# Image attention by whole image pairs, with K and V in 64x64 products, and the experts' weights split in mixing

## The chip, the cores and the metric

The program runs on one core of a Trainium2 chip. The metric is the device time of one execution in microseconds (us). Lower is better.

## What is computed

64 images of 64 channels and 64x64 pixels become 256 tokens each. A window is 4x4 pixels. The mean of a window gives the query, its 16 pixels give keys and values, and there are 8 heads of 8 channels:

```python
reduce_feats = x.mean((3, 5)).reshape(b, c, hw).transpose(0, 2, 1)
unf = x.transpose(0, 1, 2, 4, 3, 5).reshape(b, c, hw, n).transpose(0, 2, 3, 1)
q = _ln(reduce_feats, ln_q_w, ln_q_b) @ Wq.T
kv = _ln(unf, ln_kv_w, ln_kv_b) @ Wkv.T
attn = jax.nn.softmax(jnp.einsum('bhpd,bhpnd->bhpn', q * scale, k), axis=-1)
aggre = jnp.einsum('bhpn,bhpnd->bhpd', attn, v)
return reduce_feats + aggre @ proj_w.T + proj_b
```

With 128 text tokens for each sample (byte embedding, convolutions and wave packets) these make 384 tokens, which go through a linear-attention block and then a layer of 16 experts of which each token takes two.

## The kernel before

The program has five stages, each in a block of its own with a barrier behind it: `constants` (folding of weights), `text`, `windows` (the image attention), `mixing` and `experts`. Inside a stage the order on each engine is written out by hand, and engines meet only through semaphores. `windows` is what the change rewrites.

Channels of two images (samples) lie on the 128 partitions. `windows` before goes in 64 groups of 2048 pixels, half an image pair each. A group has four chunks of 512 pixels. The body for group g does three things on each engine: keys and scores of g (`cur`), statistics and query of g+1 (`nxt`), and values and output of g-1 (`prev`, `out`).

- TensorE: `p_kv` gets K (L779) or V (L815) of a chunk with a block-diagonal 128x128 matrix for both samples. `p_mean` (L784), `p_score` (L792) and `p_sq` (L829) are sets of four 32-column products with `tile_position=(0, 32 * k)`, one for each chunk. `p_w` (L801) spreads the softmax weights of the 16 sample-heads over 128 channels. A 32-bit product shows as two records in the trace. The small `p_q` products (L808, L821, L824, L834) make the centred mean, its variance, the query and the output.
- VectorE: `qk` (L922, K times query), `wv` (L951, V times weights), the sums over a window (`gather`, L912), the softmax rows (`score`, `top`, `below`, `total`, `inv`), `var` and its clamp (L962, L966), tokens (L941).
- ScalarE: `squares`, copies of `p_w` to `w_wide` (L854), `ex`, log and exponential for `rstd` (L893, L898), `w_hi` (L883), `qs` (L888).
- POOL: a tree of additions over the pixels of a window (L982 to L994), `ex_rstd`, `q_norm`, `weight`, and `w_parts` (L1012).

Each score row is held twice, 32 rows for 16 sample-heads. After the rounding of `w_hi` to half precision, the upper copy holds the high part and the lower one the rest, so that one product with 32 rows adds both:

```python
A(w_hi[:, :], weight[:, :], ACT.Copy, scale=K("low_rows"))
G.tensor_tensor(w_parts[:, u % 2, :], weight[:, :], w_hi[:, :], ALU.subtract)
mm(p_w[:, :], spread(c), w_parts[:, uv % 2, :], start=True, stop=True)
```

`constants` also loads the experts' w1 and w2 (2 MB), copies them to half precision on ScalarE (L340) and makes their low parts on VectorE (L329). `text` has four buffers `xs` loaded at its end (L661). `mixing` runs 40 steps, each for one image pair at several depths.

## Time and profile before

| | us |
|---|---|
| Median of three runs | 2135.14 (2134.54 to 2137.39) |
| The profiled execution's own time | 2133.25 |
| Its span in the profile | 2131.5 |
| TensorE busy | 1851.0 (87%) |
| VectorE busy | 1668.5 (78%) |
| ScalarE busy | 1279.9 (60%) |
| POOL busy | 1194.2 (56%) |

Busy shares are means over stages that have different limits. The stages begin at about 28 us (text), 282 us (windows), 1101 us (mixing) and 1660 us (experts). In the rows below DVE is VectorE, ACT is ScalarE, PE is TensorE and PEld its loading of weights. A number in square brackets is idle time of the engine just before the row, with what ended it. In tables by stretch the columns are the stretch, its length, then for PE, PEld, DVE, ACT and POOL the busy us with the number of instructions, the granted share of TensorE's clock, the share of DMA and GB/s.

### The profile page before, as it was taken

What the parts mean: (1) busy time and instruction counts of PE and PEld (TensorE: products, weight loads), DVE (VectorE), ACT (ScalarE), POOL (GpSimd) and SP (SyncE); (2) the same over time, 40 slices, a digit from 0 to 9 for tenths busy, and PEclk for the clock granted to TensorE, in tenths of its full rate; (3) what the DMA queues carried; (4) which work ended last, traced back from release to release, by engine and by line L of the source; (5) the groups of instructions that cost most, each with busy time, mean ns of one, the idle gap of its engine ahead of it and who ended that gap; (6) DMA issues with size and microseconds to landing.
All of it is one profiled execution on the core that took longest, in us unless ns stands there. A gap on an engine that the chain in (4) does not pass through costs nothing. (4 is left out here: it accounts for less than half of the span.)

```text
span 2131.5 us, 42907 instructions
## 1 busy us (share of the span) xinstructions
PE 1851.0 (87%) x10986; PEld 1138.9 (53%) x10987; DVE 1668.5 (78%) x4910; ACT 1279.9 (60%) x2317; POOL 1194.2 (56%) x1420
## 2 busy tenths in 40 slices
PE   3888779999999999999967898988883799999997
PEld 2555533333333333333325676666662677777776
DVE  5999959999999999999963777777873555555554
ACT  2888857767677777767646766666651334434433
POOL 0000047677677767777720466666667466666666
PEclk9888879999999999999989999999985899999999
DMA  8656502222222222222200000000001222222221
GB/s 185 134 127 140 146 20 80 79 86 91 79 79 98 79 79 82 95 79 79 79 0 1 13 28 31 28 29 27 27 32 35 63 64 54 67 67 65 67 58 29
DMA packets 122220, 143.80 MB, mean 67 GB/s; under 512 B 16974, under 2 KB 103873, under 8 KB 113808
## 3 DMA queue, kind: packets, MB, share of 16 engines
q1 hardware_dynamic: 105744, 123.37, 21.0%
q0 software_dynamic: 16384, 19.37, 2.9%
q8 instruction: 37, 0.61, 0.1%
q14 instruction: 55, 0.45, 0.1%
HBM read 101.73 MB, written 45.09 MB: 69 GB/s over the span
## 5 line engine op out<-in xcount | busy, mean ns | idle before, releaser
L1731 POOL DMA_INDIRECT out_h<-y,x_rows x320 | 314.8, 984 | 159.2 <-issue 98.6
L982 POOL TENSOR_TENSOR tree<-xs 128x1024 f32<-128x1024 f32 x64 | 164.9, 2577 | 252.8 <-POOLq L79 252.8
L815 PE MATMUL p_kv<-xs,wv 128*128 128x512 f32 x512 | 261.6, 592 | 0.0
L1676 ACT ACTIVATE act<-p_h 128x512 f32<-128x512 f32 x160 | 95.6, 597 | 268.3 <-PE p_h L1636 268.3
L1479 POOL DMA_INDIRECT pages<-rows,place_i x192 | 194.9, 1015 | 67.5 <-issue 66.9
L779 PE MATMUL p_kv<-xs,wk 128*128 128x512 f32 x512 | 232.3, 597 | 0.0
L1658 PE MATMUL p_y<-w,hid_t 128*128 x1280 | 182.6, 284 | 30.8 <-issue 22.0
L1708 DVE SCALAR_TENSOR_TENSOR hid<-p_h,x_rows,act 128x128 f32<-128x128 f32 x640 | 180.1, 344 | 37.3 <-ACT act L1676 31.7
L854 ACT ACTIVATE w_wide<-p_w 128x512 f32<-128x512 f32 x256 | 152.2, 594 | 69.7 <-PE p_w L801 61.4
L1658 PEld LDWEIGHTS p_y<-w,hid_t 128*128 128x128 f32 x1280 | 154.9, 189 | 62.5 <-issue 62.1
L1636 PE MATMUL p_h<-w,xt 128*128 x1280 | 168.9, 273 | 7.0 <-DVE hid L1708 6.0
L922 DVE TENSOR_TENSOR qk<-p_kv,qs 128x512 f32<-128x512 f32 x256 | 165.2, 682 | 10.1 <-PE p_kv L779 2.7
L951 DVE TENSOR_TENSOR wv_prod<-p_kv,w_wide 128x512 f32<-128x512 f32 x256 | 168.7, 683 | 0.0
L998 POOL TENSOR_TENSOR ex_rstd<-ex,rstd 128x512 f32<-128x512 f32 x64 | 81.6, 1274 | 154.1 <-ACT ex L868 154.1
L912 DVE TENSOR_REDUCE agg<-wv_prod 128x32 f32<-128x512 f32 x256 | 166.1, 670 | 2.3
L779 PEld LDWEIGHTS p_kv<-xs,wk 128*128 128x128 f32 x512 | 92.8, 192 | 93.5 <-issue 63.1
L1702 DVE COPY xt<-p_x 128x256 f16<-128x256 f16 x160 | 46.6, 291 | 119.3 <-PE p_x L1643 118.1
L1636 PEld LDWEIGHTS p_h<-w,xt 128*128 128x128 f16 x1280 | 124.0, 97 | 28.4 <-issue 11.1
L849 ACT ACTIVATE squares<-xs 128x2048 f32<-128x2048 f32 x64 | 127.1, 1986 | 0.0
L801 PE MATMUL p_w<-w_parts,h 128*128 128x512 f16 x256 | 98.4, 384 | 19.6 <-ACT w_wide L854 16.1
L1012 POOL TENSOR_TENSOR w_parts<-weight,w_hi 128x512 f16<-128x512 f32 x64 | 74.0, 1156 | 58.4 <-ACT w_hi L883 58.4
L1649 PE MATMUL p_ht<-f,hid 128*128 128x128 f32 x640 | 98.4, 276 | 0.5 <-DVE hid L1708 0.5
(287 smaller groups left out, 4527.0 us busy)
## 6 DMA issues: line engine op xcount, KB each, us to landing
xs<-in_x SPq DMA_DIRECT2D x64, 1024.0 KB, 5.0
pages<-pad SPq DMA_DIRECT2D x16, 1320.0 KB, 9.3
x_rows<-pages SPq DMA_DIRECT2D x160, 132.0 KB, 2.2
out_h<-y,x_rows POOLq DMA_INDIRECT x320, 2.1
ids<-in_ids SPq DMA_DIRECT2D x16, 256.0 KB, 5.2
pos<-in_pos SPq DMA_DIRECT2D x16, 256.0 KB, 3.4
pages<-rows,place_i POOLq DMA_INDIRECT x192, 2.3
raw<-in_w SPq DMA_DIRECT2D x4, 512.0 KB, 12.1
```

Source lines behind the costliest of these rows:

```text
L779: mm(p_kv[c % 3][:, :], n.wk[:, :], window_order(xs[:, u, px[c]]), start=True, stop=True).then_inc(s["k_ready"], 1)
L815: mm(p_kv[(c + 1) % 3][:, :], n.wv[:, :], window_order(xs[:, uv, px[c]]), start=True, stop=True).then_inc(s["v_ready"], 1)
L854: A(w_wide[:, c % 2, :], p_w[:, :], ACT.Copy).then_inc(s["wide_copied"], 1)
L912: V.tensor_reduce(chunk_windows(agg[:, :], c), wv[:, c % 2, :].rearrange("p (col row k) -> p col row k", col=16, row=2), X, ALU.add).then_ ...
L922: V.tensor_tensor(qk[:, c, :].rearrange("p (col row k) -> p col row k", col=16, row=2), p_kv[c % 3][:, :].rearrange("p (col row k) -> p co ...
L951: V.tensor_tensor(wv[:, c % 2, :], p_kv[(c + 1) % 3][:, :], w_wide[:, c % 2, :], ALU.mult).then_inc(s["wv_done"], 1)
L982: G.tensor_tensor(tree1[:, :].rearrange("p (y rowx) -> p y rowx", y=8), xs[:, un, :].rearrange("p (y h rowx) -> p y h rowx", h=2, rowx=128 ...
L1479: G.indirect_dma_start(out=n.pages, out_offset=bass.IndirectOffsetOnAxis(ap=place_i[:, (u - 8) % 4, r:r + 1], axis=0), in_=rows[:, (u - 8) ...
L1636: last = mm(p_h[v][:, 2 * P * je:2 * P * je + 2 * P], xt[:, v, je // 2, :], n.w12[:, bass.ds(e, 1), part, :, :].rearrange("p o w h -> p (o ...
L1658: last = mm(p_y[:, P * (je // 2):P * (je // 2) + P], hid_t[:, v, je, :], n.w[:, bass.ds(e * C + W_AT["w3"][0], C)].unsqueeze(1).broadcast_ ...
L1708: last = V.scalar_tensor_tensor(hid[:, v, je, :], by_expert(p_h[v])[:, je, 1, :], rows[:, u, je // 2, at:at + 1].bitcast(FP32), act1[:, v, ...
L1731: nc.gpsimd.indirect_dma_start(out=out_rows, out_offset=bass.IndirectOffsetOnAxis(ap=rows[:, uo, j, ROW_NO:ROW_NO + 1], axis=0), in_=y[:, ...
```

## The change

`windows` now takes a whole pair, 4096 pixels, in a step, so there are 32 steps. A step has four parts p. Each holds chunk p of the upper half of both images and chunk p of the lower half (`par`).

- `project` makes K or V of a part in four products of 64x64, one for each half and sample, at the four quarters of the array. The result has the two halves on the partitions and the two samples side by side, 1024 columns in two banks. `p_kv` has two such buffers instead of three of one bank.
- `p_stat` holds mean, squares and scores in turn. Its 128 rows are 4 parts x 2 samples x 2 halves x 8 heads, each once. Each is a sum of two sets of four products.
- `spread` takes `w_hi` and `w_lo` apart, for each sample: four half-precision products of 32 rows, into 1024 columns of `p_w`, of which there is one.
- The projection and the centring are four 64-column products of 128 columns each, the other two query products have 256 columns.
- `qk`, `wv` and the sums have 1024 columns and come four times a step. The operations on score rows keep 512 columns and come once a step.
- The order on every engine is new. `pe.sem_inc(s["fill_go"], 1)` ahead of each set of four raises a semaphore for which nothing waits.
- The experts' weights are loaded when mixing starts; steps 4 and 5 of mixing make the high parts on ScalarE, steps 5 and 6 the low parts on VectorE. `packet` of text lies in the fourth image buffer, whose pair is loaded when `windows` starts.

```diff
-                    dve.wait_ge(w12_high, which + 1)
-                    nc.vector.scalar_tensor_tensor(n.w12[:, :, 1, which, :], raw[:, which, :].rearrange("p (e j) -> p e j", e=E_N), W_SCALE,
-                                                   n.w12[:, :, 0, which, :], ALU.mult, ALU.subtract)
-                    act.wait_ge(w12_in[which], 32)
-                    nc.scalar.activation(n.w12[:, :, 0, which, :], raw[:, which, :].rearrange("p (e j) -> p e j", e=E_N), ACT.Copy,
-                                         scale=W_SCALE).then_inc(w12_high, 1)
...
-def load_group(engine, n, u, i):
-    x_dram = n.in_x.rearrange("(q b) c (h n) -> q (b c) h n", b=2, h=2)
-    engine.dma_start(n.xs[:, u, :], x_dram[2 * i + u // 2, :, u % 2, :]).then_inc(n.x_in[u], 16)
+def load_pair(engine, n, u, i):
+    x_dram = n.in_x.rearrange("(q b) c n -> q (b c) n", b=2)
+    engine.dma_start(n.xs[:, u, :], x_dram[4 * i + u]).then_inc(n.x_in[u], 16)
...
+                    def project(p_out, matrix, slot, p, ready):
+                        pe.sem_inc(s["fill_go"], 1)
+                        for par in range(2):
+                            for smp in range(2):
+                                rows = slice(C * smp, C * smp + C)
+                                last = mm(p_out[C * par:C * par + C, CHUNK * smp:CHUNK * smp + CHUNK], matrix[rows, rows],
+                                          window_order(xs[rows, slot, chunk(p, par)]), start=True, stop=True, tile_position=(C * smp, C * par))
+                        last.then_inc(s[ready], 1)
+                    def spread(p):
+                        rows = slice(32 * p, 32 * p + 32)
+                        wait(pe, s["wide_copied"], 4 * (g - 1) + p)
+                        for smp in range(2):
+                            for part in (w_hi, w_lo):
+                                last = mm(p_w[:, CHUNK * smp:CHUNK * smp + CHUNK], spread16[rows, P * smp:P * smp + P], part[rows, :],
+                                          start=part is w_hi, stop=part is w_lo, tile_position=(32 * p, 0))
+                        last.then_inc(s["wide_ready"], 1)
+                    if prev:
+                        pe.wait_ge(s["parts_done"], g)
+                        spread(0)
...
-                        for c in range(CH):
-                            if c < 3:
-                                wait(pe, s["wv_done"], 4 * (g - 2) + (3, 4, 2)[c])
-                            else:
-                                pe.wait_ge(s["qk_done"], 4 * g + 1)
-                            mm(p_kv[c % 3][:, :], n.wk[:, :], window_order(xs[:, u, px[c]]), start=True, stop=True).then_inc(s["k_ready"], 1)
+                        for p in (2, 3):
+                            pe.wait_ge(s["qk_done"], 4 * g + p - 1)
+                            project(p_kv[p % 2], n.wk, u, p, "k_ready")
+                    if prev:
+                        if cur:
+                            pe.wait_ge(s["qk_done"], 4 * g + 3)
+                        else:
+                            pe.wait_ge(s["wv_done"], 4 * (g - 2) + 3)
+                        project(p_kv[0], n.wv, uv, 0, "v_ready")
+                        spread(1)
...
+                    if prev:
+                        spread(3)
+                    if nxt:
+                        square_sums(1)
                         if prev:
+                            pe.wait_ge(s["wv_done"], 4 * (g - 1) + 3)
+                        elif cur:
+                            pe.wait_ge(s["qk_done"], 4 * g + 3)
+                        project(p_kv[0], n.wk, un, 0, "k_ready")
+                        pe.wait_ge(s["q_normed"], g + 2)
+                        mm(p_q[:, first_cols], n.wq[:, :], q_norm[:, :], start=True, stop=True).then_inc(s["q_ready"], 1)
                         if prev:
+                            pe.wait_ge(s["wv_done"], 4 * (g - 1) + 4)
+                        elif cur:
+                            pe.wait_ge(s["qk_done"], 4 * g + 4)
+                        project(p_kv[1], n.wk, un, 1, "k_ready")
...
+                        act.wait_ge(s["var_clamped"], g + 2)
+                        wait(act, s["rstd_done"], g + 1)
+                        A(var[:, :], var[:, :], ACT.Ln, bias=K("eps")).then_inc(s["var_logged"], 1)
+                        act.wait_ge(s["var_logged"], g + 2)
+                        wait(act, s["ex_rstd_done"], g + 1)
+                        wait(act, s["scored"], g + 1)
+                        A(rstd[:, :], var[:, :], ACT.Exp, scale=-0.5).then_inc(s["rstd_done"], 1)
                     if cur:
                         act.wait_ge(s["weight_done"], g + 1)
                         wait(act, s["parts_done"], g)
-                        A(w_hi[:, :], weight[:, :], ACT.Copy, scale=K("low_rows")).then_inc(s["hi_done"], 1)
-                    if nxt:
-                        act.wait_ge(s["q_ready"], g + 2)
-                        wait(act, s["qk_done"], 4 * g)
-                        A(qs[:, un % 2, :], p_q[:, query_cols], ACT.Identity, bias=n.bq[:, :]).then_inc(s["q_copied"], 1)
-                    if nxt:
-                        act.wait_ge(s["var_clamped"], g + 2)
-                        wait(act, s["rstd_done"], g + 1)
-                        A(var_log[:, :], var_pos[:, :], ACT.Ln, bias=K("eps")).then_inc(s["var_logged"], 1)
-                        act.wait_ge(s["var_logged"], g + 2)
-                        wait(act, s["ex_rstd_done"], g)
-                        wait(act, s["scored"], g)
-                        A(rstd[:, un % 2, :], var_log[:, :], ACT.Exp, scale=-0.5).then_inc(s["rstd_done"], 1)
+                        wait(act, s["wide_ready"], 4 * g)
+                        A(w_hi[:, :], weight[:, :], ACT.Copy).then_inc(s["hi_done"], 1)
...
-                        dve.wait_ge(s["sq_ready"], g + 2)
-                        wait(dve, s["var_clamped"], g + 1)
-                        V.tensor_tensor(var[:, :], p_sq[:, :], mean_sq[:, :], ALU.subtract).then_inc(s["var_done"], 1)
+                        dve.wait_ge(s["sq_ready"], 2 * g + 4)
+                        wait(dve, s["rstd_done"], g + 1)
+                        V.tensor_tensor(var[:, :], p_stat[:, :], mean_sq[:, :], ALU.subtract).then_inc(s["var_done"], 1)
+                    if prev:
+                        weighted(3)
+                    if nxt:
                         dve.wait_ge(s["var_done"], g + 2)
-                        wait(dve, s["var_logged"], g + 1)
-                        V.tensor_scalar(var_pos[:, :], var[:, :], 0.0, None, ALU.max).then_inc(s["var_clamped"], 1)
+                        V.tensor_scalar(var[:, :], var[:, :], 0.0, None, ALU.max).then_inc(s["var_clamped"], 1)
+                    if prev:
+                        gather(3)
...
-                        wait(pool, s["wide_ready"], 4 * (g - 1))
-                        G.tensor_tensor(w_parts[:, u % 2, :], weight[:, :], w_hi[:, :], ALU.subtract).then_inc(s["parts_done"], 1)
+                        wait(pool, s["wide_ready"], 4 * g)
+                        G.tensor_tensor(w_lo[:, :], weight[:, :], w_hi[:, :], ALU.subtract).then_inc(s["parts_done"], 1)
...
+                    if isinstance(j, int) and W12_AT <= j < W12_AT + 2:
+                        which = j - W12_AT
+                        act.wait_ge(w12_in[which], 32)
+                        A(n.w12[:, :, 0, which, :], raw[:, which, :].rearrange("p (e j) -> p e j", e=E_N), ACT.Copy, scale=W_SCALE).then_inc(w12_high, 1)
...
+                    if isinstance(j, int) and W12_AT < j <= W12_AT + 2:
+                        which = j - W12_AT - 1
+                        dve.wait_ge(w12_high, which + 1)
+                        V.scalar_tensor_tensor(n.w12[:, :, 1, which, :], raw[:, which, :].rearrange("p (e j) -> p e j", e=E_N), W_SCALE,
+                                               n.w12[:, :, 0, which, :], ALU.mult, ALU.subtract)
```

The order of TensorE in the middle of the image stage, before: from the last K product of a group to its first value product (`p_w` is the spread of weights, `waits` are the semaphores).

```order
L779 MATMUL p_kv<-xs,wk 128x512 [waits qk_done]
L781 ISA
L74 REGISTER_ALU [waits x_in1]
L784 MATMUL p_mean<-xs,f 32x512 [waits mean_sq_done]
L784 MATMUL p_mean<-xs,f 32x512 x3
L789 REGISTER_ALU
L792 MATMUL p_score<-qk,f 32x512 [waits scored,qk_done]
L792 MATMUL p_score<-qk,f 32x512 x3
L74 ISA [waits parts_done]
L801 MATMUL p_w<-w_parts,h 128x512 [waits wide_copied]
```

The same place of the change: from K's part 1 at the end of a step over the first spread and the projection to the first value set of the next.

```order
L743 MATMUL p_kv<-xs,wk 64x512 x3
L753 MATMUL p_w<-w_hi,h 128x512 [waits wide_copied,parts_done]
L753 MATMUL p_w<-w_lo,h 128x512
L753 MATMUL p_w<-w_hi,h 128x512
L753 MATMUL p_w<-w_lo,h 128x512
L767 MATMUL p_q<-agg,w 64x128 [waits out_biased,q_copied,reduced]
L767 MATMUL p_q<-agg,w 64x128 x3
L743 MATMUL p_kv<-xs,wk 64x512 [waits qk_done]
L743 MATMUL p_kv<-xs,wk 64x512 x3
L743 MATMUL p_kv<-xs,wk 64x512 [waits qk_done]
L743 MATMUL p_kv<-xs,wk 64x512 x3
L743 MATMUL p_kv<-xs,wv 64x512 [waits qk_done]
```

The first wait for `parts_done` stood behind all four K products, the mean and the score. It now stands ahead of K's parts 2 and 3.

ScalarE at the end of a group, before.

```order
L883 ACTIVATE w_hi<-weight,f 128x512 [waits parts_done,weight_done]
L888 ACTIVATE qs<-p_q,bq 128x128 [waits qk_done,q_ready]
L893 ACTIVATE var_log<-var_pos,f 128x512 [waits rstd_done,var_clamped]
L898 ACTIVATE rstd<-var_log 128x512 [waits scored,ex_rstd_done,var_logged]
L849 ACTIVATE squares<-xs 128x2048 [waits sq_ready,x_in0]
```

ScalarE at the end of a step of the change (`score<-score` is the log of the variance, which shares the buffer of the scores).

```order
L870 ACTIVATE w_wide<-p_w 128x1024 [waits wv_done,wide_ready]
L914 ACTIVATE qs<-p_q,bq 128x256 [waits qk_done,q_ready]
L917 ACTIVATE score<-score,f 128x512 [waits rstd_done,var_clamped]
L922 ACTIVATE rstd<-score 128x512 [waits scored,ex_rstd_done,var_logged]
L927 ACTIVATE w_hi<-weight 128x512 [waits wide_ready,parts_done,weight_done]
```

`w_hi` moved from ahead of `qs` and the log to behind the exponential.

## Rows read from the trace of the kernel before

**Rows 1.** Busy time by stretch; name, length, then busy us (count) by engine, granted clock, DMA

```profile
500.00:700.00 200.00, 195.58 (x835) 74.15 (x835) 195.82 (x322) 141.39 (x258) 141.94 (x130) 1.00 0.25 84
```

**Rows 2.** Timeline of TensorE, one group: start, length, engine, line, operation

```profile
606.16 1.07 PE L784 MATMUL p_mean<-xs,f 128*32 128x512 f32 x8
607.05 1.04 PE L792 MATMUL p_score<-qk,f 128*32 128x512 f32 x8
608.03 0.39 PE L801 MATMUL p_w<-w_parts,h 128*128 128x512 f16 x1
608.26 0.44 PE L808 MATMUL p_q<-agg,w 128*128 128x128 f32 x2
...
613.75 1.08 PE L829 MATMUL p_sq<-squares,f 128*32 128x512 f32 x8
...
615.09 3.60 PE L779 MATMUL p_kv<-xs,wk 128*128 128x512 f32 x8
```

**Rows 3.** Timeline of VectorE, the end of the same group

```profile
613.74 1.27 DVE L951 TENSOR_TENSOR wv_prod<-p_kv,w_wide 128x512 f32<-128x512 f32 x2
614.96 0.69 DVE L962 TENSOR_TENSOR var<-p_sq,mean_sq 128x512 f32<-128x512 f32 x1
615.68 1.13 DVE L966 TENSOR_SCALAR var_pos<-var 128x512 f32<-128x512 f32 x1
```

**Rows 4.** Groups of instructions by form, 500 to 700 us: busy, mean ns of one, idle before

```profile
L951 DVE TENSOR_TENSOR wv_prod<-p_kv,w_wide 128x512 f32<-128x512 f32 x65 | 42.8, 683 | 0.0
...
L982 POOL TENSOR_TENSOR tree<-xs 128x1024 f32<-128x1024 f32 x16 | 41.4, 2588 | 0.0
...
L986 POOL TENSOR_TENSOR tree<-tree 128x512 f32<-128x512 f32 x16 | 21.2, 1326 | 1.3
...
L990 POOL TENSOR_TENSOR tree<-tree 128x256 f32<-128x256 f32 x16 | 9.8, 613 | 1.3
```

**Rows 5.** Timeline of ScalarE and POOL, the same group

```profile
614.48 0.72 ACT L883 ACTIVATE w_hi<-weight,f 128x512 f16<-128x512 f32 x1 [0.78 <-POOL weight L1007]
...
616.84 0.72 ACT L893 ACTIVATE var_log<-var_pos,f 128x512 f32<-128x512 f32 x1 [1.11 <-DVE var_pos L966]
617.59 0.63 ACT L898 ACTIVATE rstd<-var_log 128x512 f32<-128x512 f32 x1
618.13 1.97 ACT L849 ACTIVATE squares<-xs 128x2048 f32<-128x2048 f32 x1
...
615.37 1.15 POOL L1012 TENSOR_TENSOR w_parts<-weight,w_hi 128x512 f16<-128x512 f32 x1 [0.92 <-ACT w_hi L883]
```

**Rows 6.** Busy time by stretch, the second group of the stage

```profile
299.30:302.70 3.40, 1.16 (x11) 0.33 (x4) 2.63 (x5) 1.68 (x4) 2.07 (x3) 1.00 0.02 5
302.70:306.10 3.40, 3.40 (x7) 1.33 (x6) 1.61 (x2) 2.70 (x5) 2.57 (x3) 0.50 0.00 0
```

**Rows 7.** Timeline of TensorE after three of its gaps

```profile
302.70 5.29 PE L779 MATMUL p_kv<-xs,wk 128*128 128x512 f32 x8
...
231.81 2.72 PE L475 MATMUL p_ctx<-w,hidden 128*128 128x2 f32 x12 [2.36 <-ACT hidden L528]
...
1089.44 0.39 PE L801 MATMUL p_w<-w_parts,h 128*128 128x512 f16 x1 [3.36 <-POOL w_parts L1012]
```

**Rows 8.** Timeline of the ends of the image stage

```profile
282.48 1.94 PE L784 MATMUL p_mean<-xs,f 128*32 128x512 f32 x8 [3.32 <-PEq L79]
...
293.39 1.45 DVE L922 TENSOR_TENSOR qk<-p_kv,qs 128x512 f32<-128x512 f32 x2
...
1077.26 2.70 DVE L922 TENSOR_TENSOR qk<-p_kv,qs 128x512 f32<-128x512 f32 x4
...
1097.05 0.29 DVE L941 SCALAR_TENSOR_TENSOR tokens<-sums,out_b 128x128 f32<-128x128 f32 x1 [0.98 <-ACT out_b L858]
```

**Rows 9.** Timeline of VectorE, the end of the set-up stage

```profile
23.40 4.49 DVE L329 SCALAR_TENSOR_TENSOR w<-raw,w 128x2048 f16<-128x2048 f32 x2
```

**Rows 10.** Timeline of ScalarE, from one mixing step to the next

```profile
1172.69 0.60 ACT L1239 ACTIVATE kv_sq<-mix 128x512 f32<-128x512 f32 x1 [1.14 <-PE mix L1225]
```

More of the change, by code:

```diff
@@ L142, in shape_constants @@
     put("vocab", (p % 64)[:, None])
-    put("low_rows", (p // 16 % 2)[:, None])
     put("row_of_ones", np.ones((1, P)))
@@ L450, in _ @@
                 run(sp, body)
-                for u in range(4):
-                    load_group(sp, n, u, 0)
+                for u in range(3):
+                    load_pair(sp, n, u, 0)
             @block.tensor
@@ new lines, in body @@
+                    if prev:
+                        pe.wait_ge(s["parts_done"], g)
+                        spread(0)
+                    if out:
+                        pe.wait_ge(s["reduced"], 4 * (g - 1))
+                        pe.wait_ge(s["q_copied"], g + 1 if cur else PAIRS)
+                        wait(pe, s["out_biased"], g - 2)
+                        for par in range(2):
+                            for smp in range(2):
+                                last = mm(p_q[C * smp:C * smp + C, IMG_T + WH * par:IMG_T + WH * par + WH], proj[:, C * par:C * par + C],
+                                          agg[:, smp, :].rearrange("p (q col row) -> p q row col", q=NP, row=2), start=True, stop=True,
+                                          tile_position=(0, C * smp))
+                        last.then_inc(s["proj_ready"], 1)
@@ L780, in body @@
+                    if prev:
+                        if not cur:
+                            pe.wait_ge(s["wv_done"], 4 * (g - 2) + 4)
+                        project(p_kv[1], n.wv, uv, 1, "v_ready")
                     if nxt:
                         pe.wait_ge(x_in[un], 16 * (i_n + 1))
-                        wait(pe, s["mean_sq_done"], g + 1)
-                        for k in range(CH):
-                            last = mm(p_mean[32 * k:32 * k + 32, :], K("mean32"), window_order(xs[:, un, px[k]]), start=True, stop=True,
-                                      tile_position=(0, 32 * k))
@@ new lines, in body @@
+                        wait(pe, s["scored"], g + 1)
+                        for par in range(2):
+                            for p in range(NP):
+                                last = mm(p_stat[32 * p:32 * p + 32, :], mean32[:, 32 * par:32 * par + 32], window_order(xs[:, un, chunk(p, par)]),
+                                          start=(par == 0), stop=(par == 1), tile_position=(0, 32 * p))
+                        last.then_inc(s["mean_ready"], 1)
+                    if prev:
+                        spread(2)
+                        pe.wait_ge(s["wv_done"], 4 * (g - 1) + 1)
+                        project(p_kv[0], n.wv, uv, 2, "v_ready")
@@ new lines, in body @@
+                    if nxt:
+                        pe.wait_ge(s["sums_done"], g + 2)
+                        wait(pe, s["out_biased"], g - 1)
+                        wait(pe, s["q_copied"], g + 1)
+                        for smp in range(2):
+                            for par in range(2):
+                                last = mm(p_q[C * par:C * par + C, WH * smp:WH * smp + WH], center[:, C * smp:C * smp + C],
+                                          sums[:, un, WH * par:WH * par + WH].rearrange("p (q row col) -> p q col row", q=NP, row=2),
+                                          start=True, stop=True, tile_position=(0, C * par))
+                        last.then_inc(s["cent_ready"], 1)
@@ new lines, in square_sums @@
+                    def square_sums(par):
+                        pe.wait_ge(s["squared"], 2 * g + par + 3)
+                        for p in range(NP):
+                            last = mm(p_stat[32 * p:32 * p + 32, :], mean32[:, 32 * par:32 * par + 32], window_order(squares[:, chunk(p, 0)]),
+                                      start=(par == 0), stop=(par == 1), tile_position=(0, 32 * p))
+                        last.then_inc(s["sq_ready"], 1)
+                    if nxt:
+                        pe.wait_ge(s["mean_sq_done"], g + 2)
+                        square_sums(0)
@@ L1105, in mixing, with _ @@
         with nc.Block() as block:
+            @block.sync
+            def _(sp):
+                for which, src in enumerate((n.in_w1, n.in_w2)):
+                    for half in range(2):
+                        sp.dma_start(raw[half * C:(half + 1) * C, which, :].rearrange("c (e j) -> c e j", e=E_N),
+                                     src.rearrange("e c j -> c e j")).then_inc(w12_in[which], 16)
             @block.tensor
@@ L1766, in build @@
             windows(nc, n)
-        mixing(nc, n)
-        experts(nc, n)
+        with nc.sbuf_tensor("w12", [P, E_N, 2, 2, HID], FP16) as n.w12:
+            mixing(nc, n)
+            experts(nc, n)
 def inputs_of(g):
```

392 lines of the change are left out of this document (188 added, 204 removed).

## The prediction

> **What bounds the kernel now.** I read the busy time by stretch first. In the image stage (from 282.48 to 1097.34 us, the stage that the change rewrites) VectorE is busy for 195.8 of 200 us and TensorE for 195.6 [rows 1]. The timeline says which of them sets the pace. One group of TensorE [rows 2] and of VectorE [rows 3] shows that VectorE's operations follow each other without a gap. So VectorE bounds the stage, with TensorE just behind it. The 64 first `qk` products start at 293.39 to 1077.26 us [rows 8], 783.9 us for 63 groups: 12.44 us a group, 24.9 us a pair. That is the number to beat, since the change takes a whole pair in a step.
>
> **What each engine has to do in a new step.** The long VectorE operations get 1024 columns. From 128 to 512 columns an operation grows from 0.29 us (L941) [rows 8] to 683 ns [rows 4], 1.02 ns a column, so 1024 columns take 1.2 us, and the next starts after some 1.15 (two of 512 take 1.27 together [rows 3]). Twelve of them are 13.8 us. The operations on score rows fall from two sets to one. A group's 12.44 us less its twelve halves at 0.62 leaves 5.0, and the wider token row adds 0.1. VectorE has **19.0 us**.
>
> TensorE: four products on different quarters of the columns take as long as one, since `p_score` follows `p_mean` after 0.89 us, and what comes after a change of shape starts 0.98 later [rows 2]. So I take 0.89 for a set, and 0.1 for each change of tile shape. That four 64x64 products run together is not in the trace. Column tiles bound it from below (0.89), and row halves one after the other from above (1.8). I take 0.9, as each has its own rows, columns and PSUM bank, and the nearest row is the column set. K and V then need 8 sets instead of 16 products. But the head weights are now spread in 4 half-precision products each, 0.23 apiece (608.03 to 608.26) [rows 2], 16 instead of 8 a pair. Mean, squares and score keep six sets. Together with the query products that is about 19.5 us. On both counts a step could take 19.5 us instead of 24.9. The waits decide whether it does.
>
> **The loop of waits.** The order of the change puts the first `spread` of a step ahead of K's products 2 and 3, behind `parts_done`. And it puts `w_hi` behind the log and exponential of the *next* pair's variance on ScalarE, where before it stood ahead of them. So one chain goes round:
>
> (a) VectorE's last `wv` of a step to the next step's first spread. `wv` 1.15, clamp to `var_log` 1.16 (615.68 to 616.84) [rows 3, 5], log to exponential 0.75, on to `w_hi` 0.54, `w_hi` to the low part on POOL 0.89, that part and its signal 1.2 [rows 5]. Sum **5.7 us**.
>
> (b) TensorE in order, from that spread to the second set of square sums. Spread 0.96 and projection 0.55; K2 until V0 2.5 (K2 1.07, signal 0.1, `qk` of 1.2, signal 0.1; K3 fills only 0.9 of it); V0 1.0, spread 0.96, score 1.9, V1 1.0, mean 1.9, spread 0.96, V2 1.0, centring 0.55, squares 1.0, V3 1.0, average 0.5, spread 0.96. Sum **16.7 us**, with 14 changes of shape.
>
> (c) That set until `var` 1.21 (613.75 to 614.96 [rows 2, 3]) and `var` until the last `wv` 0.6. Sum **1.8 us**.
>
> The loop takes **24.2 us** at full clock, 0.7 less than a pair takes now, though either engine has 5 us less to do. VectorE waits some 2.6 us for K2 and 1.5 for `var` in it.
>
> **The clock.** In (a) TensorE has only K's product 1 to do, and stands idle for some 3.3 us before the spread. This kernel shows what that may cost. In its second group TensorE was busy 1.16 of 3.4 us, and the next 3.4 us were granted half of the clock (1.2 instead of 2.4 GHz) [rows 6]. K's eight records then took 5.29 us [rows 7] instead of 3.60 [rows 2], 1.7 us more. After 2.36 us idle in the text stage twelve small products took 2.72 us at the low level. Against that, a spread that came after 3.36 us idle at the end of the stage took 0.39 us, at the high level [rows 7, 2]. The steady steps of before have no such gap, and the page grants them the full clock [rows 1]. The new step has one each time. I take 1.8 us of loss per step, between none and two such stretches (3.4), nearest to the K row, as the half clock falls on the start of (b), which nothing covers. Step: **26.0 us**, so 30 x 26.0 = 780.
>
> **Ends of the stage.** First products to first `qk`: 10.9 us before [rows 8]. The three larger additions of POOL's tree double and stand at the front, +4.5 [rows 4]: 15.4. The first step has no value half: 19. From the last pair's first `qk` to the last token: 20.1 before [rows 8]. Now 18 until the reciprocal, 3.4 for its weights, four rounds of spread and copy in one buffer 8.4, output 4.2, slow clock 2: 36. Stage: 15.4 + 19 + 780 + 36 = 850.4 against 814.9, **+35.5**.
>
> **Experts' weights.** Their two splits on VectorE end the set-up stage, 4.49 us [rows 9], with ScalarE's copies and the load ahead of them. They go, and text starts 4.5 us sooner. In mixing each of two steps gets a copy of 1.9 us on ScalarE, and the step after each one gets a split of 2.25 us on VectorE. ScalarE idles 1.14 us at that place [rows 10]. That hides part. The rest costs between 0 and 8.3; I take 3, nearer to the hidden end. The load of 2 MB runs under mixing's first four steps. Net **-1.5**. The fourth image buffer holds text's `packet` at first, so its pair is loaded when the stage starts, two steps ahead of its use: nothing.
>
> **Sum.** 2133.25 (the profiled execution's own time) + 35.5 - 1.5 = 2167.3. The median shown is 1.9 above that execution, so I say **2169 us**. In general the time is 1389.2 + 30 x step. No change is a step of 24.9.
>
> **Rivals.**
> 1. *The clock holds.* For it: the full clock after 3.36 us idle [rows 7]. Against it: the other two rows. Step 24.2, 2115 us, faster than before; with no cost for a change of shape 22.8, 2073. It decides the sign once the loss is under 0.7 us a step.
> 2. *The chain is no chain*: the weights are ready before the spread, and the step is VectorE's 19.0. It would take `w_hi` ahead of the clamp, against the order shown. With an end of 34: 1957 us.
> 3. *Row halves don't overlap.* Each of six 64x64 sets in (b) takes 0.9 more, 5.3 a step: 2328 us. Any loss of over 0.2 us a set would make the step slower than before even at full clock.
> 4. *A change of shape waits for the array to run dry.* A set's last record ends 1.07 us after its start, and weights of 0.1 load after that. At 1.17 instead of 0.99 it is +0.18 at 14 changes, 2.5 us a step: 2244 us. Rows 2 speak against it for whole and column tiles (0.98). For row tiles nothing does. The Trainium skill, "TensorEngine Tiling (Array Packing)", Key Properties, says that changing the tiling mode drains TensorE. By that rule it would be this time rather than the sum above; the trace has 0.1 us a change, and row tiles have no row here.
> 5. *The move of the experts' weights does nothing or costs its bound*: 4.5 less or 3.8 more, inside the others.
>
> **How the numbers follow.** The main case (clock lost at each gap) has 50%: steps of 24.5 to 28.3, 2124 to 2238, a tenth of it at or under no change. Rival 1 has 23%, rival 2 7%, rival 3 7%, rival 4 13%. The range leaves out rivals 2 and 3 and little else, **2080 to 2245**. A measurement of this kernel tells 0.2%, about 4 us, from no change. Faster: 20 of rival 1, 7 of rival 2 and 5 of the main case, 32%; the same 4%; slower 64%.
>
> **What the profile of the changed kernel would show.** First `qk` products 26 us apart; VectorE with a gap before `qk` 2 of some 3 to 4 us, put down to `p_kv`, and one before `var`; TensorE idle about 3.3 us before the step's first `p_w`, put down to `w_lo`; a granted clock of 0.85 to 0.95 over the stage, low at the step's start; a K or V set of eight records of some 1.07 us; text 4.5 us earlier. A clock of 1.00 makes it rival 1. VectorE without a gap makes it rival 2. Sets of 1.9 us at full clock make it rival 3, and sets that start 0.2 us late after each change rival 4. A step under 24.5 us with the clock down would mean that (a) or (b) is mis-sized.

## The result, and the profile after

The changed kernel takes **2164.2 us** (median of four executions, 2161.24 to 2166.62) against 2136.1 for the kernel before on the same chip. The ratio is 1.0125, with a 95% interval of 1.0113 to 1.0137. So it is slower, and 5 us under the forecast.

Busy time by stretch (the columns are those of [rows 1]) over the steady part, over one gap with what follows it, and over two whole steps:

```profile
300.00:1080.00 780.00, 688.39 (x4516) 189.13 (x4508) 568.28 (x608) 396.61 (x519) 386.17 (x244) 0.90 0.21 76
799.30:802.70 3.40, 0.92 (x4) 0.36 (x4) 2.49 (x3) 1.04 (x2) 2.20 (x2) 0.85 0.35 149
802.70:806.10 3.40, 3.40 (x19) 1.33 (x21) 0.00 (x0) 2.32 (x2) 3.40 (x1) 0.50 0.00 0
774.44:799.45 25.01, 21.97 (x148) 6.15 (x148) 18.79 (x22) 13.01 (x18) 12.74 (x8) 0.93 0.24 85
799.45:825.62 26.17, 23.31 (x148) 6.44 (x148) 18.71 (x21) 13.01 (x18) 12.73 (x8) 0.87 0.22 79
```

Before, VectorE was busy for 195.8 of 200 us [rows 1]. Now it is busy for 568 of 780, and TensorE for 688. No engine is full. TensorE's granted clock was 1.00 and is 0.90 on average. Some of every step runs at half clock, but not the same amount: steps of about 25 us have a granted share of 0.93, and steps of about 26.1 us have 0.87.

The list of waits from 500 to 1000 us (19 or 20 steps) says on what the engines wait: us in total, times, longest.

```profile
DVE qk L958 <- PE p_kv L743: 90.6, 32, 4.9
...
PE p_w L753 <- POOL w_lo L1050: 46.0, 19, 2.5
...
DVE score L998 <- PE p_stat L824: 21.4, 19, 1.1
```

These are the three waits of the forecast loop (`var` shares its memory with `score`, and the second `wv` buffer is a piece of `qk`, so the rows print those names). The second and the third come once a step. The first comes 32 times, since in some steps `qk` 3 waits too, for 0.58 us at 808.51. The timeline of the end of one step and the start of the next, from all engines:

```profile
796.25 0.69 DVE L998 TENSOR_TENSOR score<-p_stat,mean_sq 128x512 f32<-128x512 f32 x1 [1.13 <-PE p_stat L824]
796.86 1.22 DVE L941 TENSOR_TENSOR qk<-p_kv,w_wide 128x1024 f32<-128x1024 f32 x1
...
797.99 0.42 DVE L1003 TENSOR_SCALAR score<-score 128x512 f32<-128x512 f32 x1
...
798.44 0.72 ACT L917 ACTIVATE score<-score,f 128x512 f32<-128x512 f32 x1
799.19 0.63 ACT L922 ACTIVATE rstd<-score 128x512 f32<-128x512 f32 x1
799.45 2.35 DVE L958 TENSOR_TENSOR qk<-p_kv,qs 128x1024 f32<-128x1024 f32 x2
799.73 0.61 ACT L927 ACTIVATE w_hi<-weight 128x512 f16<-128x512 f32 x1
800.50 1.15 POOL L1050 TENSOR_TENSOR w_lo<-weight,w_hi 128x512 f16<-128x512 f32 x1 [3.29 <-ACT w_hi L927]
...
801.79 0.60 PE L753 MATMUL p_w<-w_hi,h 32*128 32x512 f16 x1 [2.48 <-POOL w_lo L1050]
...
806.70 1.23 DVE L958 TENSOR_TENSOR qk<-p_kv,qs 128x1024 f32<-128x1024 f32 x1 [4.91 <-PE p_kv L743]
```

Follow the starts. From the last `wv` (796.86) the clamp, the logarithm, the exponential, `w_hi` and `w_lo` start one behind the other, and 4.93 us later the first spread. POOL had stood idle for 3.29 us until `w_hi` came. TensorE finishes the query product, does K's product 1 (1.09 us), is idle for 2.48, and in this step then runs its spread at 1.2 GHz: its products start 0.43 us apart, against 0.22 at full clock. K's products 2 and 3 stand behind it, so VectorE waits 4.91 us for `qk` 2. In the next step the spread (827.88) still runs at full clock, and the half clock begins behind it.

The 32 first `qk` products start at 296.41, 316.34, and so on to 1080.12: a first step of 19.93 us and 30 steps of **25.46** on average, in place of 24.9 for a pair. Of the 30, 17 take 24.6 to 25.3 us and 13 take 25.9 to 26.2.

### The profile page after: what moved, and what is told of

It reads as the page before. It is cut to its first block and busy times, and to the rows that moved or that the text cites. A ratio compares the mean times of both kernels' runs of the same rounds, so it can differ in the third digit from the quotient of the medians.

```text
span 2164.8 us, 42375 instructions
## 1 busy us (share of the span) xinstructions
PE 1799.8 (83%) x12394; PEld 1043.4 (48%) x12395; DVE 1491.2 (69%) x4270; ACT 1132.6 (52%) x1836; POOL 1039.5 (48%) x1164
## 5 line engine op out<-in xcount | busy, mean ns | idle before, releaser
L1021 POOL TENSOR_TENSOR tree<-xs 128x2048 f32<-128x2048 f32 x32 | 144.9, 4527 | 253.2 <-POOLq L75 253.2
L958 DVE TENSOR_TENSOR qk<-p_kv,qs 128x1024 f32<-128x1024 f32 x128 | 152.9, 1219 | 143.2 <-PE p_kv L743 142.3
L870 ACT ACTIVATE w_wide<-p_w 128x1024 f32<-128x1024 f32 x128 | 131.8, 1030 | 227.2 <-PE p_w L753 227.2
L743 PE MATMUL p_kv<-xs,wk 64*64 64x512 f32 x1024 | 179.7, 808 | 15.8 <-DVE qk L941 11.9
L753 PE MATMUL p_w<-w_hi,h 32*128 32x512 f16 x256 | 104.8, 409 | 81.9 <-POOL w_lo L1050 81.9
L1038 POOL TENSOR_TENSOR weight<-ex,rstd 128x512 f32<-128x512 f32 x32 | 42.8, 1339 | 221.7 <-ACT ex L897 221.7
L743 PE MATMUL p_kv<-xs,wv 64*64 64x512 f32 x1024 | 145.4, 640 | 3.7 <-DVE qk L958 3.4
L874 ACT ACTIVATE squares<-xs 128x2048 f32<-128x2048 f32 x64 | 122.1, 1908 | 11.2 <-PE p_stat L824 11.1
L753 PE MATMUL p_w<-w_lo,h 32*128 32x512 f16 x256 | 104.8, 409 | 0.0
L1740 ACT ACTIVATE hid_t<-p_ht 128x512 f32<-128x512 f32 x160 | 95.5, 597 | 3.8 <-PE p_ht L1709 1.6
L941 DVE TENSOR_TENSOR wv_even<-p_kv,w_wide 128x1024 f32<-128x1024 f32 x64 | 78.6, 1227 | 20.4 <-PE p_kv L743 20.0
```

What stands on the lines that cost most here:

```text
L743: last = mm(p_out[C * par:C * par + C, CHUNK * smp:CHUNK * smp + CHUNK], matrix[rows, rows], window_order(xs[rows, slot, chunk(p, par)]), ...
L753: last = mm(p_w[:, CHUNK * smp:CHUNK * smp + CHUNK], spread16[rows, P * smp:P * smp + P], part[rows, :], start=part is w_hi, stop=part is ...
L870: A(w_wide[:, p % 2, :], p_w[:, :], ACT.Copy).then_inc(s["wide_copied"], 1)
L874: A(squares[:, :], xs[:, un, HALF * par:HALF * par + HALF], ACT.Square).then_inc(s["squared"], 1)
L958: V.tensor_tensor(qk[:, p, :, :].rearrange("p s (w k) -> p s w k", k=WIN), p_kv[p % 2][:, :].rearrange("p (s w k) -> p s w k", s=2, k=WIN) ...
L1021: G.tensor_tensor(tree1[:, :].rearrange("p (y rowx) -> p y rowx", rowx=128), halves[:, :, 0, :], halves[:, :, 1, :], ALU.add).then_inc(s[" ...
```

## Experiments

All were run beside the kernel before. Times are medians of device us, and the ratio is to the kernel before. A step is the mean of the last 30 intervals between first `qk` products in the profiled execution. The experiments ran on other chips of the same kind, on which the kernel before took 2136.0 to 2139.8 us, so a difference in us between runs can be some 4 us off; the ratios are free of that.

| Run | us | ratio (95%) | step |
|---|---|---|---|
| the change | 2164.2 | 1.0125 (1.0113 to 1.0137) | 25.46 |
| `w_hi` first | 2046.9 | 0.9569 (0.9551 to 0.9587) | 21.66 |
| K 2, 3 first | 2102.5 | 0.9814 (0.9786 to 0.9843) | 23.52 |
| `w_hi` first, spread(1) early | 2045.8 | 0.9561 (0.9543 to 0.9578) | 21.63 |
| gap filled | 2111.6 | 0.9871 (0.9852 to 0.9890) | 23.76 |
| `w_lo` twice | 2220.2 | 1.0391 (1.0374 to 1.0409) | 27.31 |
| clamp alone | 2161.9 | 1.0119 (1.0102 to 1.0136) | 25.49 |
| combined | 2017.3 | 0.9443 (0.9427 to 0.9459) | 21.10 |
| combined, tail filled | 2016.8 | 0.9438 (0.9422 to 0.9454) | 21.09 |
| weights' move alone | 2136.3 | 0.9999 (0.9983 to 1.0015) | - |

**1. `w_hi` ahead of the next pair's statistics.** The one edit that breaks the chain:

```diff
                         widen(3)
+                    if cur:
+                        act.wait_ge(s["weight_done"], g + 1)
+                        wait(act, s["parts_done"], g)
+                        wait(act, s["wide_ready"], 4 * g)
+                        A(w_hi[:, :], weight[:, :], ACT.Copy).then_inc(s["hi_done"], 1)
                     if nxt:
                         act.wait_ge(s["q_ready"], g + 2)
...
                         A(rstd[:, :], var[:, :], ACT.Exp, scale=-0.5).then_inc(s["rstd_done"], 1)
-                    if cur:
-                        act.wait_ge(s["weight_done"], g + 1)
-                        wait(act, s["parts_done"], g)
-                        wait(act, s["wide_ready"], 4 * g)
-                        A(w_hi[:, :], weight[:, :], ACT.Copy).then_inc(s["hi_done"], 1)
```

> The kernel after, with w_hi on ScalarE moved ahead of qs, the logarithm and the exponential of the next pair's variance. Theory (the loop of waits through w_hi sets the step, 25.46 us): w_hi and its low part now run beside wv and the clamp, the first spread of a step comes some 2.4 us after the last wv instead of 4.9, TensorE's gap is under 1.5 us, the granted clock stays at full level, the step falls to 20.5 to 21.5 us and the time to 2025 to 2045 us (T = 1400 + 30 x step). Rival (TensorE's or VectorE's own work, or the count of spreads, sets the step, and the order on ScalarE is indifferent): no change, 2160 to 2168 us. Second rival (chain shorter, but the clock falls all the same): a step near 22.5 us, 2075 us.

Measured: 2046.9 us, 117 less than the change, from an edit that adds and removes no instruction. It is 2 us above the range of the theory, and the step 0.2 above its own. The timeline of the same place:

```profile
613.95 1.21 DVE L941 TENSOR_TENSOR qk<-p_kv,w_wide 128x1024 f32<-128x1024 f32 x1
...
614.43 0.63 ACT L915 ACTIVATE w_hi<-weight 128x512 f16<-128x512 f32 x1 [0.98 <-POOL weight L1046]
...
615.22 1.29 POOL L1050 TENSOR_TENSOR w_lo<-weight,w_hi 128x512 f16<-128x512 f32 x1 [0.91 <-ACT w_hi L915]
615.30 1.09 PE L743 MATMUL p_kv<-xs,wk 64*64 64x512 f32 x8 [0.38 <-DVE qk L941]
...
616.57 0.39 PE L753 MATMUL p_w<-w_hi,h 32*128 32x512 f16 x1 [0.17 <-POOL w_lo L1050]
...
618.14 1.98 PE L743 MATMUL p_kv<-xs,wk 64*64 64x512 f32 x16
...
620.67 1.09 PE L743 MATMUL p_kv<-xs,wv 64*64 64x512 f32 x8 [0.55 <-DVE qk L958]
```

The spread comes 2.62 us after the last `wv` instead of 4.93. TensorE is idle for 0.38, 0.17 and 0.55 us, 1.1 in a step. The stretch from 300 to 980 us is granted the full clock:

```profile
300.00:980.00 680.00, 634.44 (x4596) 173.19 (x4596) 587.41 (x624) 405.12 (x526) 393.85 (x247) 1.00 0.24 87
```

So the loop through `w_hi` set the step. TensorE is idle for only 1.1 of some 21.6 us now, so its own work is most of what is left. The rival that the order is indifferent falls, and so does the one with a shorter chain at half clock.

**2. K's products 2 and 3 ahead of the first spread**, on TensorE alone:

```diff
+                    if cur:
+                        for p in (2, 3):
+                            pe.wait_ge(s["qk_done"], 4 * g + p - 1)
+                            project(p_kv[p % 2], n.wk, u, p, "k_ready")
                     if prev:
                         pe.wait_ge(s["parts_done"], g)
                         spread(0)
...
-                    if cur:
-                        for p in (2, 3):
-                            pe.wait_ge(s["qk_done"], 4 * g + p - 1)
-                            project(p_kv[p % 2], n.wk, u, p, "k_ready")
```

> The kernel after, with K's products 2 and 3 ahead of the first spread on TensorE (they need qk 0 and 1 only, not the weights). Theory: part of TensorE's idle time is filled by 2.2 us of work that had been behind the wait, and VectorE's gap of 4.9 us before qk 2 goes. The loop loses the K pieces of its TensorE part (K2 1.07, its signals, qk 1.2, some 3.2 us): 25.46 less 3.2 is 22.3 us a step, about 2065 us, if the clock holds a little better than now, 22.3 to 23.8 in any case (2065 to 2115 us). Rival (the order is indifferent because TensorE's own work sets the step): no change, 2160 to 2168 us.

Measured: 2102.5 us, a step of 23.52, near the upper end of the theory's range (22.3 to 23.8). In the profile most steps are 23.8 and a few 22.5. The chain through `w_hi` still stands, but useful work lies in the gap. The two kinds of step differ in the clock: the step from 501.17 to 523.63 (22.46 us) was granted 1.00, the next one (23.84) 0.93. From 500 to 700 us the clock is 0.93.

**3. `w_hi` first, and spread(1) ahead of V0**:

```diff
                     if prev:
+                        spread(1)
                         if cur:
                             pe.wait_ge(s["qk_done"], 4 * g + 3)
...
                         project(p_kv[0], n.wv, uv, 0, "v_ready")
-                        spread(1)
```

> w_hi moved as in the run before, and the second spread put ahead of V's product 0 on TensorE, where it fills the wait for qk 2. Theory: on top of the gain of w_hi alone, TensorE saves the stall between K3 and V0 (some 0.65 us a step): a step of 20.0 to 20.9 us, 2010 to 2030 us, some 15 to 20 us under w_hi alone. Rival (the stall is not on the path once VectorE or the copies of w_wide set it): the same time as w_hi alone within 5 us.

Measured: 2045.8 us, against 2046.9 of run 1. The theory said 15 to 20 us less, and it is wrong. The stall in front of V0 is gone, but another of the same length comes at the means, which wait until VectorE has read the score from `p_stat`.

```profile
600.12 2.36 DVE L958 TENSOR_TENSOR qk<-p_kv,qs 128x1024 f32<-128x1024 f32 x2 [0.41 <-PE p_kv L743]
...
601.84 1.09 PE L743 MATMUL p_kv<-xs,wv 64*64 64x512 f32 x8
...
603.09 1.23 DVE L941 TENSOR_TENSOR wv_even<-p_kv,w_wide 128x1024 f32<-128x1024 f32 x1 [0.61 <-PE p_kv L743]
...
605.49 0.68 DVE L967 TENSOR_TENSOR score<-p_stat,rstd 128x512 f32<-128x512 f32 x1
...
606.31 1.92 PE L803 MATMUL p_stat<-xs,f 128*32 128x512 f32 x16 [0.51 <-DVE score L967]
```

The spread lasts longer than the stall that it fills. V0 starts 1.72 us after `qk` 2, where run 1 has 1.37. So VectorE waits 0.61 us for V0's product instead of 0.26, and behind that `wv` and its sum it reads the score at 605.49, too late for the means. Moving work into one stall only shifted the idle time to another place on the same chain.

**4. The gap filled.** Eleven half-precision products of 512 columns run between K's product 1 and the first spread, written to `p_w` and overwritten by the spread: work added that no result uses.

```diff
+                    if nxt and cur:
+                        wait(pe, s["wide_copied"], 4 * g)
+                        for _ in range(11):
+                            mm(p_w[:, 0:CHUNK], n.h[:, 0:P], n.h[:, 0:CHUNK], start=True, stop=True)
```

> The kernel after, with 11 half-precision products of 512 columns added to each step between K's product 1 and the first spread, written to p_w, where the spread overwrites them (work that no result uses). They fill TensorE's gap and add nothing to the path. Theory (part of the step is the price of the half clock): granted clock 1.00 over the stage, first spreads 0.23 apart instead of 0.43, step 23.6 us instead of 25.46, 2164 less 30 x 1.9 = 2108 us. Rival (the half clock falls on work that waits anyway): clock 1.00, step and time unchanged, 2160 to 2168 us. If the products delay the spread, the step is longer by what they reach beyond it.

Measured: 2111.6 us, clock 1.00 over the stage, and a step of 23.76. In its timeline the spread starts 4.87 us after the last `wv` (4.93 in the change), so nothing on the path moved:

```profile
619.38 1.21 DVE L945 TENSOR_TENSOR qk<-p_kv,w_wide 128x1024 f32<-128x1024 f32 x1
...
621.76 2.55 PE L857 MATMUL p_w<-h 128*128 128x512 f16 x11
624.25 0.38 PE L753 MATMUL p_w<-w_hi,h 32*128 32x512 f16 x1
```

So the half clock cost 25.46 less 23.76, **1.7 us a step** on average, and the rest of the loop is 23.8 at full clock. For the change's two kinds of step it is about 1.2 us (clock 0.93) and 2.4 us (0.87).

**5. `w_lo` computed twice**, once into a spare tile ahead of the real one (extra work in the chain, nothing else):

```diff
+                        G.tensor_tensor(w_spare[:, :], weight[:, :], w_hi[:, :], ALU.subtract).then_inc(s["spare_done"], 1)
                         G.tensor_tensor(w_lo[:, :], weight[:, :], w_hi[:, :], ALU.subtract).then_inc(s["parts_done"], 1)
```

> The kernel after, in which POOL computes the low part once more into a spare tile ahead of w_lo: 1.15 to 1.3 us of work put into the chain between w_hi and the first spread, and nowhere else. Theory (the loop passes through it): the step grows by what is added, 25.46 + 1.2 = 26.6 us, and the time by 36 us to some 2200 us; up to 10 us more if the longer gap of TensorE brings more half clock. Rival (POOL and the chain are not on the path): 2160 to 2168 us.

Measured: 2220.2 us, 56 more, a step of 27.31 (+1.85). The added operation is 1.15 long. The loop passes through it, and the theory's 36 to 46 us were too few by 10. The remaining 0.7 a step is the clock: nearly all steps are now of the slow kind, 27.3 us at a granted share of 0.87 or 0.88 (0.87 from 300 to 1130 us, 0.90 in the change). Against the change's steps at 0.87 (26.1) they are 1.1 to 1.2 longer, which is the added operation.

**6. The first clamp by itself.** In the changed kernel the stage's first clamp takes 4.42 us, where one of the same size takes 0.42 in the steps. It ends 0.28 us after the POOL operation that was running when it started:

```profile
291.68 4.52 POOL L1021 TENSOR_TENSOR tree<-xs 128x2048 f32<-128x2048 f32 x1
292.06 4.42 DVE L1003 TENSOR_SCALAR score<-score 128x512 f32<-128x512 f32 x1
...
296.41 2.34 DVE L958 TENSOR_TENSOR qk<-p_kv,qs 128x1024 f32<-128x1024 f32 x2
```

```diff
                     if nxt:
+                        if isinstance(g, int) and g == 0:
+                            pool.wait_ge(s["var_clamped"], 1)
                         pool.wait_ge(x_in[un], 16 * (i_n + 1))
```

> The kernel after, in which POOL waits in the first step for the first clamp before it starts the tree of the second pair. Theory (a VectorE operation with both operands in SBUF waits until a running POOL operation ends): the first clamp takes 0.42 us instead of 4.42, the first qk comes some 3 to 4 us earlier after the start of the stage (16 to 17.3 us instead of 20.2), the time falls by 1 to 4 us. Rival (the long clamp has another cause, such as the first use of its form): it still takes over 3 us, and the time is the same.

Measured: the clamp takes 0.43 us, so the cause is shown. The rest of the expectation missed: `qk` comes only 0.9 us earlier (295.47), since its query product then arrives last. From 290 to 293 us TensorE was granted 0.50 of its clock in this execution and 1.00 in the change's, and that product starts 1.7 us later (293.84 against 292.14).

```profile
292.86 0.43 DVE L1003 TENSOR_SCALAR score<-score 128x512 f32<-128x512 f32 x1
293.37 4.54 POOL L1022 TENSOR_TENSOR tree<-xs 128x2048 f32<-128x2048 f32 x1 [1.74 <-DVE score L1003]
...
295.47 2.35 DVE L958 TENSOR_TENSOR qk<-p_kv,qs 128x1024 f32<-128x1024 f32 x2 [2.18 <-ACT qs L914]
```

The time, 2161.9, is 2.3 below the change, inside the theory's 1 to 4, but the two ratios' intervals overlap, so a gain in time is not shown.

**7. A combined version**: runs 1 and 3, the edit of run 6, spread(2) ahead of the means, and the first pair's tree on VectorE (its four additions, moved from POOL's program to VectorE's for that pair). What is new of it on TensorE and POOL:

```diff
                         project(p_kv[1], n.wv, uv, 1, "v_ready")
+                        spread(2)
...
-                        spread(2)
                         pe.wait_ge(s["wv_done"], 4 * (g - 1) + 1)
...
-                    if nxt:
+                    if nxt and not (isinstance(g, int) and g < 0):
+                        if isinstance(g, int) and g == 0:
+                            pool.wait_ge(s["var_clamped"], 1)
                         pool.wait_ge(x_in[un], 16 * (i_n + 1))
```

> w_hi ahead and spread(1) ahead of V0 as in the runs before, and three edits more: spread(2) ahead of the means (the mean set waits 0.5 us for the score read in that run), the first pair's tree on VectorE (4.3 us instead of POOL's 8.7), POOL's second tree behind the first clamp. Theory: step 21.44 less 0.4 is 21.0 us (13 us in all) if TensorE's stall is filled, stage start 7 to 8 us shorter: 2045.8 - 13 - 7 = 2026 us. Rival (TensorE's stall moves to the next wait again, as it did with spread(1)): step 21.4, 2038 us.

Measured: **2017.3 us**, 5.6% under the kernel before, 6.8% under the change, and 9 less than expected. Its step is 21.10 over 30 intervals and 20.88 in the middle. The stall before the means is gone. The stage's first `qk` comes 12 us after the stage's start (20.2 in the change).

**8. The same with the tail's gap filled** by 30 products into `p_stat` ahead of the last pair's first spread (work that no result uses).

```diff
+                    if prev and not cur:
+                        wait(pe, s["scored"], g)
+                        for _ in range(30):
+                            mm(p_stat[:, :], n.h[:, 0:P], n.h[:, 0:CHUNK], start=True, stop=True)
                     if prev:
                         pe.wait_ge(s["parts_done"], g)
                         spread(0)
```

> The combined version with 30 half-precision products of 512 columns on TensorE ahead of the last pair's first spread, in the gap of 7.2 us (written to p_stat, which nothing reads any more; work that no result uses). Theory (the last pair's value half runs at the half clock after that gap): its spreads are 0.22 apart instead of 0.43 and its V sets 1.09 us instead of 1.99, the tail is 4 to 7 us shorter, 2019 to 2022 us where the combined version is at 2026. Rival (the tail waits for copies and VectorE, not for TensorE): no difference over 1 us.

Measured: in the profile the last pair's first `qk` to the last token takes 35.8 us instead of 40.3, 4.5 less, and the spreads are 0.22 apart. The median is only 0.5 lower, with overlapping intervals. The profiled execution gained 2.5 in all: its first `qk` came 1.3 us later, with a granted clock of 0.50 from 275 to 283 us against 0.79 in run 7, and mixing took 1.0 longer. Why these differ is open; the gain is shown for the tail and not for the kernel.

**9. The experts' weights alone**: the kernel before with that part of the change and the old image stage. In the set-up stage:

```diff
-                for which in range(2):
-                    dve.wait_ge(w12_high, which + 1)
-                    nc.vector.scalar_tensor_tensor(n.w12[:, :, 1, which, :], raw[:, which, :].rearrange("p (e j) -> p e j", e=E_N), W_SCALE,
-                                                   n.w12[:, :, 0, which, :], ALU.mult, ALU.subtract)
```

and the same operation, with its load and ScalarE's copy, in mixing's steps 4 to 6, as in the change.

> The kernel before with one part of the change alone: the experts' weights are loaded and split in mixing instead of in the set-up stage, the image stage is the old one. Theory (from the two traces: text 6.7 us earlier, mixing and experts 5.0 us longer): 1.7 us faster, 2134 where the kernel before is at 2136, ratio 0.9985 to 1.000. My forecast was 1.5 faster from -4.5 and +3. Rival (the longer mixing in the changed kernel came from the image stage's ending, not from the weights): text 6.7 us earlier and mixing unchanged, 6 to 7 us faster, ratio 0.997.

Measured: no difference (0.9999, 0.9983 to 1.0015). By the profile, text starts at 22.0 instead of 28.2 and mixing at 1094.8 instead of 1100.8 (6.0 less), and mixing with the experts takes 4.5 more (1035.2 against 1030.7). So the longer mixing belongs to the weights and not to the new image stage, and the two nearly cancel: the 1.5 us between them is too little to be seen in the times.

## Why the prediction was right

The forecast was 2169 us and 26.0 a step. Measured: 2164.2 and 25.46. Not every term was right, and some errors cancel.

| Term | Forecast | Measured |
|---|---|---|
| (a) last `wv` to first spread | 5.7 | 4.93 |
| (b) that spread to the second square sums | 16.7 | 17.1 (clock held) |
| (c) on to the last `wv` | 1.8 | 1.74 |
| clock lost a step | 1.8 | 1.7 |
| step | 26.0 | 25.46 |
| first products to first `qk` | 15.4 | 20.2 |
| first step | 19 | 19.9 |
| 30 steps | 780 | 763.8 |
| tail | 36 | 45.4 |
| image stage | 850.4 | 849.4 |
| start of text | -4.5 | -6.7 |
| mixing and experts | +3 | +5.0 |

The steps of the stage came out 16.2 us under the forecast, and its first `qk`, first step and tail 15.1 over (4.8, 0.9 and 9.4). That the whole is right to 5 us is therefore in part luck. What the forecast had right is the loop, its three waits and the sign.

- **The loop** is shown from three sides. Shortened it gives time back (run 1), lengthened by 1.15 us it takes at least that (run 5), and without it neither TensorE nor VectorE keeps the step above 21.7. The sum closes too: run 4's 23.76 less the 2.31 us by which run 1 shortens (a) is 21.45, and run 1 has 21.66. (b) is run 4's step of 23.76 less its (a) and (c).
- **(a) was 0.8 too long.** I took the clamp at its 1.13 of before [rows 3]. It is 0.42 now: before, `w_parts` ran on POOL at that moment [rows 5], and run 6 shows what that does to a clamp. The other links stand as priced.
- **The clock** fell in each step, and run 4 priced it at 1.7, near my 1.8. That holds for the mean alone. I had one price for every step, near the 1.7 us of one K row at half clock; the steps of the change lose 1.2 or 2.4 us, and run 2's two kinds of step differ by 1.4. Rival 1 had the full clock after the 3.36 us gap in its favour [rows 7]. The choice of the K row over that one was right. With rival 1's price of 24.2 run 4 agrees to 0.5.
- **Rival 2** is near to what run 1 is: `w_hi` ahead of the clamp. There the step is 21.7, mostly TensorE's work, and not VectorE's 19.0. TensorE's own load is about 20.3 (run 7's 20.88 less 0.38 and 0.25 idle), where I counted 19.5, so my 1957 us for that case was too low by 60 to 90.
- **Rival 3 falls.** A set of 64x64 products, eight records in four quarters of the array, takes 1.09 us with its tail, and a second one behind it adds 0.89 (618.14 1.98 for sixteen, run 1). That is what one column set takes (0.89 [rows 2]). The Trainium skill, "TensorEngine Tiling (Array Packing)", Key Properties, says that different tiles can load weights and multiply in parallel; the trace agrees.
- **Rival 4 falls by size.** In run 1 a set is followed by one of the same shape after 0.89 and by one of another shape after 1.02 (620.67 to the spread at 621.69 in its timeline). So this change of shape costs 0.13 us, near my 0.1 and short of the 0.28 of that rival. The Trainium skill's rule in the same section, that a change of tiling mode drains TensorE, may well hold; if so, it costs those 0.13 here.
- **The start was mis-sized by 4.8.** I had lengthened the tree alone. But from the first centring product (285.11) to the first `qk` it takes 11.3 us, where the kernel before took 5.9. The clamp behind POOL's operation is 0.9 of that (run 6: 10.4 us, with the clock at 0.50 until 293 us). In run 7, with the full clock from 283 us on, it is 7.1. Before, this place was at half clock too (0.50 from 285 to 291 us).
- **The tail was mis-sized by 9.4.** To the reciprocal 21.3 where I took 18, with the clock at 0.69 and then 0.50 from 1080 to 1088 us (16.4 in run 7, at full clock); its weights 3.1 (3.4), four rounds of spread and copy 16.4 where I took 8.4 and 2 for the clock, output 4.7 (4.2). Run 8's four rounds, in the order of run 7, take 11.1 at full clock (16.0 in run 7): 2.7 of the miss is the rounds themselves, and the other 3.3 nearly all what the clock cost beyond my 2. The change's rows show it, the second spread 4.8 us behind the first:

```profile
1104.47 0.60 PE L753 MATMUL p_w<-w_hi,h 32*128 32x512 f16 x1 [7.16 <-POOL w_lo L1050]
...
1109.26 0.60 PE L753 MATMUL p_w<-w_hi,h 32*128 32x512 f16 x1
```

- **The experts' weights** were right in sum (-1.7 against -1.5) with both terms too small. VectorE's other set-up work ends at 21.2 us now, and the splits of [rows 9] started at 23.40: the wait of 2.2 us ahead of them went as well. In mixing the two copies of 1.90 and the two splits of 2.28 us are hidden less than I took.

## What to carry to other kernels

When an edit makes the busy engines' work smaller, look at the order in which each engine's queue runs across the step's boundary. Draw the loop that goes round once a step, through every wait, before summing engine time. Here one instruction of 0.6 us behind three that had nothing to do with it cost 3.8 us in each step, and turned a gain of 4% into a loss of 1%. An idle gap on TensorE costs a second time, in the clock of what follows it. Work that is put into a stall can outlast it and delay the same chain, so that the stall comes back at a later place (run 3) until that place is covered too (run 7).

## What the runs showed of the hardware that I had not expected

- Two of VectorE's operations, both with all operands in SBUF, wait for a running POOL operation and end 0.28 us after it: the clamp above took 4.42 us against POOL's 4.52, which had started 0.38 earlier; the output's `scalar_tensor_tensor` takes 0.41 alone and 0.99 under `weight` on POOL (817.69 to 819.03, ended 819.31). `qk` and `wv`, with one operand in PSUM, keep their 1.22 beside the same tree, as `qk` at 806.70 does. `agg`, a sum from SBUF to SBUF with one input, is not slowed either: 1.21 us beside `w_lo` on POOL in run 1 (615.41). The Trainium skill, "SBUF — State Buffer", section "SBUF: two separate sides", says that VectorE and GpSimd share a port pair, that it is an exclusive lock, and that the loser is blocked for the whole instruction. The trace agrees, with 0.28 us from POOL's end to VectorE's.
- Filling an idle gap with products that nobody reads is worth 2.5% here (run 4), since it keeps the 2.4 GHz level. Removing the gap is worth 5.5%. The length of a gap alone does not tell whether the clock falls: gaps of 2.3 to 2.6 us brought half clock in every step of the change, and the one of 3.36 us in the kernel before did not [rows 7].
